# A vision tower on one core: the input arrives already turned, instead of being turned by TensorE

### Which function is being tuned?

```python
h = s4d_kernel(log_dt, x, B, inv_A_real, A_imag, 1024)      # K = 2 * einsum('chn,hnl->chl', Cc, exp(dtA * l)).real
h = concatenate([broadcast(cls_tok), h], axis=1)            # (64, 129, 1024)
h = h + attn(layernorm(h), Lambda_ri, p_ri, q_ri, Vc_ri, Ct_ri, Bp, D, log_step)   # FFT convolution along the 1024, plus D * u
h = h + ffn(layernorm(h), W_base, b_base, W_router, b_router, lora_A, lora_B)      # base + sparsemax-weighted experts
```

### What was edited?

`kernel()` now lays x out before the launch, with the state and its part on the first axis, then tile, plain or exchanged, head, batch. A tile's load brings both copies, 128 KB instead of 64 KB, straight onto the partitions where the products read them. The four transposes a tile and ScalarE's two copies are gone, and VectorE's products read x_in in SBUF instead of p_x in PSUM. The load of a later tile waits on the products instead of on the transposes. TensorE no longer waits on the copies nor on the products before it uses p_x.

```diff
-        x_in = sb("x_in", [C, 2, TH, P])
-        x_swap = sb("x_swap", [C, 2, TH, P])
+        x_in = sb("x_in", [P, 2, 2, TH, C])
...
             def load_x(t, par):
-                load(x_in[:, par, :, :], x_rows[:, bass.ds(TH * (t - 1), TH), :], f"ld_x{par}")
+                load(x_tile(par), x_tiles[:, bass.ds(t - 1, 1), :].rearrange("p t f -> p (t f)"), f"ld_x{par}")
...
-                    sp.wait_ge(S["x_t"], t + 1)
+                    sp.wait_ge(S["g_prod"], t + 1)
                     load_x(t + 3, 1 - par)
...
-                if nxt:
-                    pe.wait_ge(S["x_sw"], t + 1)
-                    if feed:
-                        pe.wait_ge(S["g_prod"], t)
...
-                if nxt:
-                    for h in range(TH):
-                        pe.transpose(p_x[:, h * C:(h + 1) * C], x_in[:, prv, h, :], ident[0:C, 0:C])
-                        last = pe.transpose(p_x[:, (TH + h) * C:(TH + h + 1) * C], x_swap[:, prv, h, :], ident[0:C, 0:C])
-                    last.then_inc(S["x_t"], 1)
...
                     pe.wait_ge(S["u_split"], t + 1)
-                    if nxt:
-                        pe.wait_ge(S["g_prod"], t + 1)
...
-            def swap(par):
-
-                for r in range(2):
-                    ins = act.activation(x_swap[:, par, :, r::2], x_in[:, par, :, 1 - r::2], ACT.Copy)
-                ins.then_inc(S["x_sw"], 1)
...
-                dve.wait_ge(S["x_t"], t)
+                dve.wait_ge(S[f"ld_x{par}"], 16 * turn)
                 dve.wait_ge(S["power_done"], t)
                 for k, g in enumerate((g_a, g_b)):
-                    x = p_x[:, k * TH * C:(k + 1) * TH * C].rearrange("p (h c) -> p h c", h=TH)
-                    ins = dve.tensor_tensor(g[:, :, :, :], bcast(x, 2, NB), bcast(uw[:, par, k, :, :], 3, C), mul)
+                    ins = dve.tensor_tensor(g[:, :, :, :], bcast(x_in[:, par, k, :, :], 2, NB), bcast(uw[:, par, k, :, :], 3, C), mul)
                 ins.then_inc(S["g_prod"], 1)
...
+    x = arrays["x"].reshape(C, TILES, TH, N, 2)
+    both = np.stack([x, x[..., ::-1]])
+    arrays["x"] = np.ascontiguousarray(both.transpose(4, 5, 2, 0, 3, 1).reshape(P, TILES, 2, TH, C))
```

More of the change, by code:

```diff
@@ L152, in build @@
                  "w_mean w_cent w_tr w_hi_s w_lo_s r_tr r_evac ar_mean ar_cent ar_done "
-                 "angles waves turn_low power_done x_sw x_t g_prod g_done g_hi_s g_split q_done q_hi_s q_split "
+                 "angles waves turn_low power_done g_prod g_done g_hi_s g_split q_done q_hi_s q_split "
                  "h1T h1_t h1hi h1lo h1row h1_sb mvar1 rs1 y_mm h2_s h2T h2hi h2lo mvar2 rs2 h2b "
@@ L195, in build @@
         k_rows = hw[0:NB, :]
-        x_rows = a["x"].rearrange("c h n r -> c h (n r)")
+        x_tiles = a["x"].rearrange("p t k h c -> p t (k h c)")
         def heads(t):
@@ L279, in arithmetic, with x_tile @@
             return ts, tt, stt, copy, exp_parts
+        def x_tile(par):
+            return x_in[:, par, :, :, :].rearrange("p k h c -> p (k h c)")
         @block.sync
@@ L319, in _ @@
             for t in (1, 2):
-                load(x_in[:, t % 2, :, :], x_rows[:, TH * (t - 1):TH * t, :], f"ld_x{t % 2}")
+                load(x_tile(t % 2), x_tiles[:, t - 1, :], f"ld_x{t % 2}")
             sp.wait_ge(S["s4_sum"], 1)
@@ L347, in store @@
                     sp.dma_start(dst, res[k * C:(k + 1) * C, par, :]).then_inc(S[f"stored{par}"], 16)
-            sp.wait_ge(S["x_t"], 1)
+            sp.wait_ge(S["g_prod"], 1)
             load_x(3, 1)
@@ L651, in _ @@
             high_w(7)
-            act.wait_ge(S["ld_x1"], 16)
-            swap(1)
             waves(1)
@@ L667, in step @@
                     high_g(t + 1)
[L668 to L672, removed]
                 if cur:
@@ L1038, in aggregate, with products @@
                 dve.bn_aggr(mv[:, :], st[:, s, :, :].rearrange("p a b -> p (a b)")).then_inc(S[name], 1)
-            def products(t, par):
-                dve.wait_ge(S["x_t"], t)
+            def products(t, par, turn):
+                dve.wait_ge(S[f"ld_x{par}"], 16 * turn)
                 dve.wait_ge(S["power_done"], t)
                 for k, g in enumerate((g_a, g_b)):
-                    x = p_x[:, k * TH * C:(k + 1) * TH * C].rearrange("p (h c) -> p h c", h=TH)
-                    ins = dve.tensor_tensor(g[:, :, :, :], bcast(x, 2, NB), bcast(uw[:, par, k, :, :], 3, C), mul)
+                    ins = dve.tensor_tensor(g[:, :, :, :], bcast(x_in[:, par, k, :, :], 2, NB), bcast(uw[:, par, k, :, :], 3, C), mul)
                 ins.then_inc(S["g_prod"], 1)
@@ L1082, in step @@
                         dve.wait_ge(S["g_split"], t)
-                    products(t + 1, prv)
+                    products(t + 1, prv, turn + 2 - par)
                 if cur:
```

### What does the profiler show before the change?

How to read it: one execution, slowest core, us unless ns; L and a number is a source line. 1 busy time by engine, 2 the same in 40 slices (tenths; PEclk the granted TensorE clock), 3 DMA queues, 4 the chain that set the end, 5 groups by cost and what they waited for, 6 DMA issues and landing times.

```text
span 1642.7 us, 28002 instructions
## 1 busy us (share of the span) xinstructions
PE 1581.3 (96%) x9834; PEld 1518.7 (92%) x9834; DVE 1204.6 (73%) x2514; ACT 481.2 (29%) x760; POOL 958.3 (58%) x1209
## 2 busy tenths in 40 slices
PE   2589999999999999999999999999999999999998
PEld 1579999999999999999999999999999999999998
DVE  5777777777777777777777778777777777787774
ACT  2632323232232323232322323232323222222220
POOL 1376566655656565666556565656665665656550
PEclk9889999999999999999999999999999999999999
DMA  4200101100110111011001101110111011011101
GB/s 94 93 2 23 30 14 29 29 19 24 29 29 14 29 29 29 14 29 29 21 22 29 29 14 29 29 29 14 29 29 25 19 29 29 14 29 29 29 13 39
DMA packets 28181, 45.75 MB, mean 28 GB/s; under 512 B 13618, under 2 KB 18107, under 8 KB 28164
## 3 DMA queue, kind: packets, MB, share of 16 engines
q1 hardware_dynamic: 28164, 45.53, 10.9%
HBM read 11.69 MB, written 33.82 MB: 28 GB/s over the span
## 4 chain that ended last, share of the span: by engine, by line
PE 94%; DVE 2%; DMA 1%; ACT 1%; issue 0%; SPq 0%; DVEq 0%
PE p_f L371 19%; PE p_f L373 19%; PE p_f L372 19%; PE p_a L371 9%; PE p_a L372 8%; PE p_a L373 8%; PE p_b L486 4%; PE p_b L517 4%; PE p_a L392 2%; PE p_x L490 1%; PE p_x L372 1%; PE p_x L371 1%; PE p_x L373 1%; DMA g_b<-in_k_half 1%; PE p_x L491 0%
## 5 line engine op out<-in xcount | busy, mean ns | idle before, releaser
L371 PE MATMUL p_f<-wa_hi,h_hi 128*128 128x386 f32 (+1 forms) x1560 | 536.7, 344 | 0.0
L373 PE MATMUL p_f<-wa_hi,h_lo 128*128 128x386 f32 (+1 forms) x1560 | 530.5, 340 | 0.0
L372 PE MATMUL p_f<-wa_lo,h_hi 128*128 128x386 f32 (+1 forms) x1560 | 530.0, 340 | 0.0
L371 PEld LDWEIGHTS p_f<-wa_hi,h_hi 128*128 128x128 f32 x1560 | 294.2, 189 | 5.0
L372 PEld LDWEIGHTS p_f<-wa_lo,h_hi 128*128 128x128 f32 x1560 | 295.6, 189 | 2.6
L373 PEld LDWEIGHTS p_f<-wa_hi,h_lo 128*128 128x128 f32 x1560 | 294.8, 189 | 0.0
L765 POOL TENSOR_TENSOR power<-wave,size 128x128 f32<-128x128 f32 x64 | 60.4, 944 | 292.4 <-ACT wave L577 292.4
L810 POOL TENSOR_TENSOR g_a<-g_a,g_b 128x1024 f32<-128x1024 f32 x64 | 153.4, 2397 | 112.0 <-DVE g_b L1046 112.0
L825 POOL TENSOR_TENSOR h_bias<-h,biases 128x1024 f32<-128x1024 f32 x65 | 154.9, 2383 | 93.0 <-DVE h L1112 93.0
L1068 DVE SCALAR_TENSOR_TENSOR res<-p_f,rstd,res 128x250 f32<-128x250 f32 x65 | 31.1, 478 | 201.6 <-PE p_f L373 201.6
L1033 DVE BATCH_NORM_STATS2 st<-h 128x6 f32<-128x512 f32 x260 | 166.6, 683 | 4.0 <-ACT h L665 1.8
(11 more groups left out here) (177 smaller groups left out, 3265.8 us busy)
## 6 DMA issues: line engine op xcount, KB each, us to landing
out<-res SPq DMA_DIRECT2D x129, 256.0 KB, 3.1
res<-in_L_ffn_W_base SPq DMA_DIRECT2D x8, 512.0 KB, 3.5
x_in<-in_x SPq DMA_DIRECT2D x64, 64.0 KB, 2.7
biases<-in_L_ffn_lora_A SPq DMA_DIRECT2D x8, 64.0 KB, 3.1
h<-in_L_ffn_lora_B SPq DMA_DIRECT2D x1, 512.0 KB
h_t<-kpad SPq DMA_DIRECT2D x1, 512.0 KB, 5.2
biases<-in_L_ffn_b_base SPq DMA_DIRECT2D x1, 512.0 KB, 3.0
g_a<-in_k_half SPq DMA_DIRECT2D x1, 256.0 KB
```

Source lines behind the costliest of these rows:

```text
L371: pe.matmul(o, x_hi, y_hi, start=start, stop=False)
L372: pe.matmul(o, x_hi, y_lo, start=False, stop=False)
L373: return pe.matmul(o, x_lo, y_hi, start=False, stop=stop)
```

### How fast was the old version?

| | before |
|---|---|
| median of 3 runs | 1645.74 us (1644.43 to 1645.81) |
| span of the profiled execution | 1642.7 us |
| TensorE matmul busy | 1581.3 us, 96% |
| VectorE busy | 1204.6 us, 73% |
| GpSimd busy | 958.3 us, 58% |
| ScalarE busy | 481.2 us, 29% |
| DMA | 45.75 MB, 28 GB/s in the mean |
| mean granted TensorE clock | 0.992 |

### What was predicted before the run?

TensorE was taken to bound the steady part; dropping the x transposes saves 0.53 us a tile, 34 us in all, with nothing counted for ScalarE, the load or VectorE, giving 1612 us, range 1606 to 1623.

### What happened to the run time?

Slower: a run takes 0.64% more time than it did.

The changed kernel takes 1655.95 us in the median of 4 runs (1655.41 to 1656.73), against 1645.78 us before (1644.43 to 1647.01). The ratio is 1.0064, 95% interval 1.005 to 1.0079: slower by 0.6%, where faster was forecast.

The account below looks back on a forecast made before the run.

Parts of the forecast that it names:

- What leaves TensorE's stream: TensorE, each tile: the four transposes of x and its exchanged copy go, gaining 0.53 us a tile, 34 us.
- They should keep their length: VectorE's products, now reading SBUF on both sides, stay as long: an equal-sized tensor_tensor takes 1216 ns, against 1225 from PSUM.
- That stretch starts from the triangle's end, so it moves along with TensorE: VectorE's work up to h2: it shifts with TensorE's triangle, so h2 stays ready 0.33 us before its transposes.
- The way to slower: Products at 1089 ns per 512 columns add 2 us of VectorE a tile, ending near 1656 us; slower given 0.03.
- The slack: VectorE's last operation before the h2 transposes ends at 829.05, 0.33 us before TensorE reaches them at 829.38.

### Why was the prediction wrong?

The main cause: with x in SBUF, VectorE's products read two SBUF inputs at a time when GpSimd reads SBUF too, the two engines hold each other up, and through GpSimd's later g_lo the last h2 operation of the tile comes after the moment at which TensorE needs it. (Here g_lo is the low part of the summed products, which GpSimd computes; h2 is the convolution's output with h1 added back, which TensorE turns for the feed-forward; the triangle is the convolution's matmuls, from which h2 comes.) TensorE loses more at that wait than the four transposes had cost. With that one h2 operation reading its second input from PSUM, and nothing else changed, the kernel took 1609.32 us instead of 1655.95.

- **What leaves TensorE's stream.** The prediction took 0.53 us a tile, 34 us in all, for the four transposes. This was right: the h1 transposes led to the triangle in 0.79 us after the change, 1.35 before, and with the products fed from PSUM by a ScalarE copy, transposes still out, the kernel took 1609.75 us against 1644.74 before, 35 us less.
- **"They should keep their length", said of the products.** This step failed. The prediction compared the products with another tensor_tensor that reads SBUF alone and takes 1216 ns. That one keeps its length in the profile after too (1215 ns), but it runs at another place of the step, and there it starts ahead of GpSimd's operation (843.45 against 843.85 us in one tile), so it is GpSimd that waits: its operation took 1136 ns in the mean, and 496 in the run with h2's second input in PSUM, where in the tile read it came after VectorE's had ended. The products took 1567 and 1749 ns instead of 1225 and 1215, and GpSimd's two short operations beside them rose from 732 and 293 ns to means of 1687 and 1225. With only those two operations moved to a later place in GpSimd's order the products took 1400 and 1512 ns and the kernel 1627.74 us. Where an operation stands, and which engine works beside it, belongs to its price.
- **"That stretch starts from the triangle's end, so it moves along with TensorE", said of VectorE's work up to h2.** This failed with it. The stretch from the triangle to h2 hung on two things, the triangle's end and the end of GpSimd's g_lo. The trace before showed it: the two h2 operations took 2.08 us and ended 1.22 us behind g_lo, at 829.05 and 827.83, while the same pair takes 1.41 us when one input lies in PSUM. The mean of 1089 ns was read as a pace of the operation; half of them take 748 ns or less (the line below: minimum, median and maximum), and with one input in PSUM all 130 take 739 to 749. The rest was waiting. g_lo depends on the products, and h2 came 0.89 us later after the triangle's start (10.62 us against 9.73), more than its slack.

```profile
L1112 DVE SCALAR_TENSOR_TENSOR h<-h,rstd x130: 734/748/1831, 93.5 to 1610.7; 128x512 f32<-128x512 f32 x130
```

- **The way to slower.** The prediction named 2 us more of VectorE's products as the strongest way, ending near 1656 us. The time came out there by chance: h2 did come too late, but not by that road. That price does not follow from its terms: 2 us less 0.33 of slack and 0.53 of gain would be 1.14 us a tile and end near 1719 us, and the time in which VectorE idled for TensorE in the tile before (0.64 us ahead of the products, 1.14 ahead of the second centring operation) was left out of it. In the runs the products grew by 0.88 us, not 2, and VectorE still waited 0.25 us for TensorE before its second centring operation. With the products still 0.47 us longer than before but h2 free of GpSimd, TensorE's wait was gone. The delay came through GpSimd.
- **The sum.** In one tile halfway through the span, 0.56 us were won, the h2 transposes came 0.62 us later after the triangle (10.68 against 10.06), and the product with q 0.06 us later behind them (0.85 against 0.79): 0.12 us lost. Over all, the 46.6 us of loss (1655.95 - 1609.32) are 0.73 us a tile, of which this tile shows 0.68; what the rest is was not looked for.
- **The slack.** That there was some was right: with h2's second input from PSUM and the transposes kept, the kernel before took 1646.01 us against 1644.74, ratio 1.0006 (0.9996 to 1.0015), so before the change h2 did not hold TensorE. Its size of 0.33 us was taken to the start of the first h2 transpose; the weight load of that transpose, which waits for h2 as well, started at 829.20, only 0.15 us behind h2's end at 829.05.

The Trainium skill, "SBUF — State Buffer", section "Who interferes with whom", says that a VectorE instruction with two SBUF inputs contends with a GpSimd instruction that reads SBUF. The Trainium skill, "SBUF — State Buffer", section "Summary: rules for kernel authors", adds that of two such instructions the second to issue is blocked until the first has finished. By that rule the move of x from PSUM to SBUF puts the products under GpSimd's hold; the traces here agree: in the run with GpSimd's order changed, one and the same GpSimd operation took 1.73 us where it started behind a product and 0.74 us where it started ahead of one.

### What carries over to other kernels?

When an operand moves from PSUM to SBUF, look at what GpSimd does in the same microseconds, not only at the mean length of a similar instruction: where minimum and mean of an instruction differ, the difference may be a wait that the profile books as work. Work taken off the limiting engine brings its gain only if the feeders' slack, here at most 0.33 us a tile, survives the new arrangement; follow the chain through all engines, one that is far from busy included. An input that exists in both memories can be read from PSUM to keep VectorE and GpSimd apart, and here this was the whole difference between 1656 and 1609 us.

### What did the runs show of the hardware?

A VectorE operation with two SBUF inputs and a GpSimd tensor_tensor did not share the time; whichever started second waited for the other to end. A product of 1.22 us took 1.75 us behind a GpSimd operation of 0.73 us, and that one took 1.72 us behind the product ahead of it. With one input in PSUM, VectorE's h2 operation took 739 to 748 ns in all 130 cases, also beside a GpSimd operation of 2.4 us, and 1528 ns in the mean with both inputs in SBUF. With one GpSimd operation left beside the products, the order of starts decided which product of a pair paid: GpSimd's 0.23 us ahead cost the first product, the first product 0.08 us ahead cost the second.
